# Transposing x one head at a time, 64 rows by 128 columns, in a Mamba2-style layer on one Trainium2 core

## The chip, the cores and the metric

The kernel runs on one core of one Trainium2 chip. The metric is the device time of one execution in microseconds (us). Before the change the median of three runs is 1818.03 us (1816.43 to 1820.84). The profile is of one more execution, which took 1820.69 us; its span, from the first to the last instruction, is 1818.9 us.

## The reference

One post-norm layer on 2 sequences of 512 tokens of width 512, in f32. What it computes, cut to the part that matters here:

```
proj = hidden @ in_proj_w.T                      # gate, xBC, dt
xBC  = silu(causal_conv4(xBC) + conv_b)          # x [tokens, 128 heads, 64], B and C [tokens, 8 groups, 128]
dt   = clip(softplus(dt + dt_bias), 0.001, 100)
cs   = cumsum(dt * A) within each chunk of 128 tokens
xdt  = x * dt[..., None]
Ydiag = einsum('bchls,bcshp->bclhp', (C @ B.T) * tril(exp(cs_l - cs_s)), xdt)
Yoff  = (C @ carried state) * exp(cs);   state = decay * state + B.T @ (xdt * decay_states)
y    = Ydiag + Yoff + x * D
out  = groupwise_rmsnorm(y * silu(gate)) * norm_w @ out_proj_w.T
x1   = layernorm(hidden + out);  result = layernorm(x1 + ffn(x1))
```

## The kernel before

The work of the scan is cut into `U` = 16 units (2 sequences times 8 groups of 16 heads), and each unit into `CPB` = 4 chunks of 128 tokens, so that there are 64 steps, numbered n, with u = n // 4 and q = n % 4. While step n runs the scan, the input projections, convolutions and gates of the next unit are worked in between (the "jobs" of `jobs_of`, matmuls at L1093 into three PSUM banks called `ring`). Every engine has its own written-out program for the whole kernel, in a fixed order, and the engines meet by semaphores alone. There is no scheduler or planner.

The convolution leaves x with channels on the partitions: `xc` holds, for a unit, 8 tiles of 128 channels (two heads of 64 channels each) by 512 tokens, and then one tile for B and one for C. The scan needs x with tokens on the partitions. So TensorE transposes, for each step, the 8 tiles of 128 channels by 128 tokens into `pA`, which is two PSUM banks of 512 floats (`x_by_token`, L1159). In each transpose a tile of x is the operand loaded into the array, and the 128 by 128 identity matrix (`ident`) streams through. VectorE then reads `pA`, multiplies by dt of each head, and writes `xdt` in SBUF (`scaled_x`, L825), 16 heads by 64.

Within a step TensorE's order is: a job; B by C and the transpose of B (L1202, L1203); for q > 0 the product of the carried state with C (L1208); more jobs; for q < 3 the new state (L1222); the norm sum and the output projection of the step before (L1148, L1136 to L1142); more jobs, at places that depend on q; the transposes of x of the NEXT step (L1159); and last the product of `xdt` with the score matrix `E` (L1244), which waits for `score_done`. The product at L1244 has 64-column weights, one head each. Heads alternate between the two halves of the array's columns, `pB[k % 2 * HD:...]`. A plain f32 matmul shows as two matmul instructions in the trace, and a transpose as one.

VectorE's part of a step ends with `scores` (L872, two halves), which multiplies `E` by the masked product of B and C and gives `score_done`. For q = 1 it first makes the low parts of the output weights (`scale_wo`, L920, 8 of them).

Of the kernel before, what the change touches and what calls it, by code (L numbers as in the profile page):

```python
# [9 lines left out]
ALU = mybir.AluOpType  # L10
# [3 lines left out]
P = 128  # L14
# [4 lines left out]
G, HG, HD = 8, 16, 64  # L19
NH = G * HG  # L20
GC = HG * HD
XT = GC // P
# [13 lines left out]
S_DT, S_DEC, S_CD, S_CS = range(NSTAT)  # L36
# [9 lines left out]
def build(nc, hid_t, hid_rows, w_pieces, w_dt, conv_wb, chan, dt_bias, w_out, ffn_gate, ffn_up, ffn_down,  # L46
          neg_heads, identity, tri, last_row, out, cs_rows, ecs_rows, stat_rows, sums):
    with ExitStack() as ctx:
        def sb(name, shape, dtype=F32):
            return ctx.enter_context(nc.sbuf_tensor(name, shape, dtype))  # L50
# [9 lines left out]
        def ps(name, n):  # L60
            return ctx.enter_context(nc.psum_tensor(name, [P, n], F32))
# [9 lines left out]
        xc = sb("xc", [P, 2, CT, S])  # L71
# [4 lines left out]
        xdt = sb("xdt", [P, HG, HD])  # L76
# [5 lines left out]
        gst = sb("gst", [P, 2, S_CS, CPB, HG])  # L82
# [3 lines left out]
        ident = sb("ident", [P, P])  # L86
# [11 lines left out]
        pA = ps("pA", 2 * 512)  # L98
# [111 lines left out]
        def kO(n):  # L210

            return 3 * (n // CPB) + max(n % CPB - 1, 0)

        def kS(n):

            return 3 * (n // CPB) + n % CPB
# [5 lines left out]
        def heads(col):  # L222
            return col.unsqueeze(2).broadcast_to((P, HG, HD))

        def hview(t):
            return t[:, 0:GC].rearrange("p (h d) -> p h d", h=HG)
# [40 lines left out]
        for n in range(NS):  # L267
            j = jobs_of(n)
            p = [("p", n - 1)] if n else []
# [11 lines left out]
        def cno(u, t):  # L281

            return u * CT + t + 1
# [488 lines left out]
        def _(dve):  # L772
# [44 lines left out]
            def scaled_x(n):  # L817
                u, q = divmod(n, CPB)
                if q == 0:
                    dve.wait_ge(gst_in[u % 2], 16 * (u // 2 + 1))  # L820
                dve.wait_ge(xt_mm, n + 1)
                if n:
                    dve.wait_ge(yd_mm, n)
                    dve.wait_ge(xds_done, kS(n))
                dve.tensor_tensor(xdt[:, :, :], hview(pA), heads(gst[:, u % 2, S_DT, q, :]), ALU.mult  # L825
                                  ).then_inc(xdt_done, 1)

            def finish_y(n):
# [155 lines left out]
            for n in range(NS):  # L984
                u, q = divmod(n, CPB)
                j = jobs_of(n)
                scaled_x(n)
                if n:
                    finish_y(n - 1)
# [70 lines left out]
        def _(pe):  # L1060
# [89 lines left out]
            def x_by_token(n):  # L1150
                u, q = divmod(n, CPB)
                if q == 0:
                    pe.wait_ge(conv_out, cno(u, XT - 1))
                    if n:
                        pe.wait_ge(yo_done, kO(n))
                else:
                    pe.wait_ge(st_done, kS(n))
                for t in range(XT):
                    mm = pe.transpose(pA[:, t * P:(t + 1) * P], xc[:, u % 2, t, q * P:(q + 1) * P], ident[:, :])  # L1159
                mm.then_inc(xt_mm, 1)  # L1160

            for h in range(2):
# [2 lines left out]
            for c in range(NCH):  # L1165
                for k in range(KT):
                    mm = pe.matmul(pA[:, c * P:(c + 1) * P], hid_raw[:, k, c * P:(c + 1) * P], w_dt_raw[:, k, :],
                                   start=(k == 0), stop=(k == KT - 1))
# [4 lines left out]
            for c in range(2):  # L1173
                mm = pe.matmul(pA[:, c * 512:(c + 1) * 512], triu[:, :], ez[:, c * 512:(c + 1) * 512],
                               start=True, stop=True)
# [3 lines left out]
            for c in range(2):  # L1179
                mm = pe.matmul(pB[:, c * 512:(c + 1) * 512], bT[:, :], csf[:, c * 512:(c + 1) * 512],  # L1180
                               start=True, stop=True)
            mm.then_inc(pre_pe, 1)
            for c in range(NCH):
                mm = pe.transpose(pA[:, c * P:(c + 1) * P], csf[:, c * P:(c + 1) * P], ident[:, :])
# [3 lines left out]
            pe.wait_ge(pre_dve, 11)  # L1188
            pe.wait_ge(pool_const, 3)
            x_by_token(0)  # L1190

            for n in range(NS):
                u, q = divmod(n, CPB)
# [10 lines left out]
                if q:  # L1204
                    pe.wait_ge(xdt_done, n + 1)
                    pe.wait_ge(st_done, kS(n))
                    for t in range(XT):
                        mm = pe.matmul(pA[:, t * P:(t + 1) * P],  # L1208
                                       prev[:, 2 * t:2 * t + 2, :].rearrange("p a b -> p (a b)"),
                                       x[:, XT + 1, :], start=True, stop=True)  # L1210
# [3 lines left out]
                if q < CPB - 1:  # L1214
# [6 lines left out]
                    for h in range(2):  # L1221
                        mm = pe.matmul(pA[:, h * 512:(h + 1) * 512], bT[:, :],  # L1222
                                       xds[:, h * HALF:(h + 1) * HALF, :].rearrange("p a b -> p (a b)"),
                                       start=True, stop=True)
# [9 lines left out]
                if n + 1 < NS:  # L1234
                    x_by_token(n + 1)
# [7 lines left out]
                for k in range(HG):  # L1243
                    mm = pe.matmul(pB[k % 2 * HD:(k % 2 + 1) * HD, k // 2 * P:(k // 2 + 1) * P],  # L1244
                                   xdt[:, k, :], E[:, n % 2, k, :], start=True, stop=True)
# [66 lines left out]
```

## Time and profile before

| what | value |
|---|---|
| median of 3 runs | 1818.03 us (1816.43 to 1820.84) |
| the profiled execution | 1820.69 us |
| its span | 1818.9 us |
| TensorE matmul (PE) busy | 1764.2 us, 97% |
| TensorE weight load (PEld) busy | 1415.5 us, 78% |
| VectorE (DVE) busy | 1345.5 us, 74% |
| ScalarE (ACT) busy | 1120.5 us, 62% |
| GpSimd (POOL) busy | 888.7 us, 49% |

How to read it: busy time is the union of the times in which an engine has an instruction running. For TensorE a matmul's recorded time covers its passage through the array, so consecutive matmuls overlap in the records, and a group's length is better read from where the next group starts. Weight loads are listed apart from matmuls, and run beside them. The span less PE's busy time is 54.7 us.

### The profile page before, as it was taken

To read this page: it belongs to the slowest core of one execution; us is meant where nothing else is said; L and a number is where in the kernel's file an instruction comes from. 1 tells how busy PE (TensorE), PEld (TensorE's weight loads), DVE (VectorE), ACT (ScalarE), POOL (GpSimd) and SP (SyncE) were. 2 spreads that over 40 slices of the span, in tenths; PEclk is the share of its full clock that TensorE was granted. 3 is DMA by queue.
4 is the path that set the end of the run, shared out by engine and by line. 5 is a ranking of instruction groups with operands and counts; after the bars stand their busy time and mean duration, and the time that the engine had idled before them with its cause. 6 is when DMAs were issued, how large, how long until landed. Compare 5 with 4: busy or idle time off the path is not lost. (4 is left out here: it accounts for less than half of the span.)

```text
span 1818.9 us, 25809 instructions
## 1 busy us (share of the span) xinstructions
PE 1764.2 (97%) x9648; PEld 1415.5 (78%) x9648; DVE 1345.5 (74%) x1624; ACT 1120.5 (62%) x1466; POOL 888.7 (49%) x643
## 2 busy tenths in 40 slices
PE   7889999999999999899999999999999999999998
PEld 6678888888878888778888887888888887786583
DVE  4678887888888988789887888888888888563112
ACT  4776757676766667576757576776667676551120
POOL 3345555554554656345555454555645454453140
PEclk9999999999999999999999999999999999899999
DMA  4733535353434435344735343434434343533130
GB/s 142 246 101 105 172 105 172 103 157 111 155 103 144 132 114 168 105 143 128 207 105 170 101 160 101 156 112 130 146 114 160 109 158 94 162 87 100 29 91 23
DMA packets 166524, 232.93 MB, mean 128 GB/s; under 512 B 26272, under 2 KB 98592, under 8 KB 166144
## 3 DMA queue, kind: packets, MB, share of 16 engines
q1 hardware_dynamic: 166400, 231.28, 41.5%
q8 instruction: 78, 1.28, 0.3%
q14 instruction: 46, 0.38, 0.1%
HBM read 224.94 MB, written 6.29 MB: 127 GB/s over the span
## 5 line engine op out<-in xcount | busy, mean ns | idle before, releaser
L1093 PE MATMUL ring<-hid,w 128*128 128x512 f32 (+1 forms) x3984 | 969.6, 398 | 12.1 <-DVE hid L1021 4.6
L1093 PEld LDWEIGHTS ring<-hid,w 128*128 128x128 f32 (+1 forms) x3984 | 742.5, 189 | 186.1 <-issue 27.1
L509 POOL TENSOR_TENSOR w<-w_room,w 128x512 fp32r<-128x512 f32 (+1 forms) x332 | 424.5, 1285 | 481.6 <-ACT w L616 480.4
L784 DVE SCALAR_TENSOR_TENSOR cacc<-ring,cpar,cacc 128x511 f32<-128x511 f32 (+2 forms) x480 | 358.9, 748 | 229.0 <-ACT cacc L626 215.4
L626 ACT ACTIVATE cacc<-ring,cpar 128x512 f32<-128x512 f32 x160 | 123.8, 774 | 228.2 <-PE ring L1093 221.3
L616 ACT ACTIVATE w<-w_room 128x512 fp32r<-128x512 f32 (+1 forms) x332 | 203.7, 620 | 13.1 <-DMA w_room<-ffn_up 6.5
L694 ACT ACTIVATE E<-E 128x1024 f32<-128x1024 f32 x128 | 135.2, 1056 | 102.5 <-DVE E L864 102.4
L634 ACT ACTIVATE xc<-cacc 128x512 f32<-128x512 f32 x160 | 101.0, 631 | 112.1 <-DVE cacc L784 110.2
L864 DVE TENSOR_TENSOR E<-E,pM 128x1024 f32<-128x1024 f32 x128 | 155.1, 1212 | 1.7
L545 POOL TENSOR_TENSOR yhl<-y,yhl 128x1024 fp32r<-128x1024 f32 x64 | 153.7, 2401 | 0.0
L872 DVE TENSOR_TENSOR E<-E,pM 128x1024 f32<-128x1024 f32 x128 | 149.8, 1211 | 0.0
L553 POOL TENSOR_TENSOR small<-small 128x1 f32<-128x1 f32 x64 | 35.2, 549 | 228.9 <-DVE small L904 228.9
L523 POOL TENSOR_TENSOR xD<-xc,chp 128x1024 f32<-128x1024 f32 x64 | 121.5, 1898 | 45.3 <-DVE pB L835 45.3
L531 POOL TENSOR_TENSOR xds<-xdt,gst 128x1024 f32<-128x1024 f32 x48 | 91.4, 1905 | 106.3 <-DVE xdt L825 106.3
L1244 PE MATMUL pB<-E,xdt 128*64 128x128 f32 x2048 | 125.9, 276 | 11.6 <-DVE E L872 11.6
L1136 PE MATMUL ring<-wo,yhl 128*128 128x512 f32 x512 | 134.2, 404 | 0.0
L700 ACT ACTIVATE E<-E 128x1024 f32<-128x1024 f32 x128 | 128.5, 1052 | 0.7
L1244 PEld LDWEIGHTS pB<-E,xdt 128*64 128x64 f32 x2048 | 110.5, 137 | 23.7 <-DVE E L872 15.4
L1142 PE MATMUL ring<-wo,yhl 128*128 128x512 f32 x512 | 126.6, 389 | 0.0
L1139 PE MATMUL ring<-wo,yhl 128*128 128x512 f32 x512 | 126.5, 389 | 0.0
L1139 PEld LDWEIGHTS ring<-wo,yhl 128*128 128x128 f32 x512 | 96.1, 188 | 20.0
L1142 PEld LDWEIGHTS ring<-wo,yhl 128*128 128x128 f32 x512 | 96.1, 188 | 20.0
(103 smaller groups left out, 2105.5 us busy)
## 6 DMA issues: line engine op xcount, KB each, us to landing
w_room<-w_pieces SPq DMA_DIRECT2D x288, 256.0 KB, 2.9
E<-cs_rows SPq DMA_DIRECT2D x128, 512.0 KB, 4.7
wo_room<-w_out SPq DMA_DIRECT2D x64, 512.0 KB, 5.4
ecsb<-ecs_rows SPq DMA_DIRECT2D x96, 256.0 KB, 4.3
w_room<-ffn_gate SPq DMA_DIRECT2D x20, 256.0 KB, 3.1
w_room<-ffn_up SPq DMA_DIRECT2D x20, 256.0 KB, 3.2
wo_room<-hid_t SPq DMA_DIRECT2D x2, 1024.0 KB, 6.2
acc<-hid_rows SPq DMA_DIRECT2D x8, 256.0 KB, 4.5
```

What stands on the lines that cost most here:

```text
L509: pool.tensor_tensor(w[:, k, 1, :, 0:r], w_room[:, k, 1, :, 0:r], w[:, k, 0, :, 0:r].bitcast(F32), ALU.subtract).then_inc(w_lo, 1)
L545: pool.tensor_tensor(yhl[:, 1, :, :], y[:, :, :], yhl[:, 0, :, :].bitcast(F32), ALU.subtract).then_inc(y_lo, 1)
L616: act.activation(w[:, k, 0, :, 0:r], w_room[:, k, 1, :, 0:r], ACT.Copy).then_inc(w_hi, 1)
L694: act.activation(ev, ev, ACT.Relu, scale=-1.0).then_inc(relu_done, 1)
L784: dve.scalar_tensor_tensor(out=o, in0=bank(job)[:, 0:S - d], scalar=cpar[:, u % 2, t, TAPS - 1 - d:TAPS - d], in1=o, op0=ALU.mult, op1=ALU ...
L864: dve.tensor_tensor(ev, ev, col.unsqueeze(2).broadcast_to((P, HALF, P)), ALU.subtract).then_inc(seg_done, 1)
L872: dve.tensor_tensor(ev, ev, cbm.unsqueeze(1).broadcast_to((P, HALF, P)), ALU.mult).then_inc(score_done, 1)
L1093: mm = pe.matmul(bank(job)[0:r, :], w[:, wslot(job), x, k, 0:r], hid[:, v, k, :], start=(i == 0), stop=(i == len(passes) - 1))
L1136: pe.matmul(bank(job)[:, :], yhl[:, 0, t, :], wo[:, 0, t, :], start=(t == 0), stop=False)
L1139: pe.matmul(bank(job)[:, :], yhl[:, 1, t, :], wo[:, 0, t, :], start=False, stop=False)
L1142: mm = pe.matmul(bank(job)[:, :], yhl[:, 0, t, :], wo[:, 1, t, :], start=False, stop=(t == XT - 1))
L1244: mm = pe.matmul(pB[k % 2 * HD:(k % 2 + 1) * HD, k // 2 * P:(k // 2 + 1) * P], xdt[:, k, :], E[:, n % 2, k, :], start=True, stop=True)
```

## The change

The transpose of x is done by head: for each of the 8 tiles there are two transposes, of 64 rows (one head's channels) by 128 columns (tokens). The first takes partitions 0 to 63 of `xc` and the upper left 64 by 64 corner of `ident`, the second partitions 64 to 127 and the lower right corner. Each gives 128 by 64 outputs. The first head of every tile goes to the first bank of `pA`, the second head to the second bank; before, the two heads of a tile lay side by side, four tiles to a bank. VectorE's multiply reads `pA` in the new order and writes `xdt` in the old one, so nothing else changes.

```diff
@@ scaled_x, VectorE
-                dve.tensor_tensor(xdt[:, :, :], hview(pA), heads(gst[:, u % 2, S_DT, q, :]), ALU.mult
+                by_pair = gst[:, u % 2, S_DT, q, :].rearrange("p (t r) -> p t r", r=2)
+                dve.tensor_tensor(xdt[:, :, :].rearrange("p (t r) d -> p t r d", r=2),
+                                  pA[:, :].rearrange("p (r t d) -> p t r d", r=2, t=XT),
+                                  by_pair.unsqueeze(3).broadcast_to((P, XT, 2, HD)), ALU.mult
                                   ).then_inc(xdt_done, 1)
@@ x_by_token, TensorE
                 for t in range(XT):
-                    mm = pe.transpose(pA[:, t * P:(t + 1) * P], xc[:, u % 2, t, q * P:(q + 1) * P], ident[:, :])
+                    for r in range(2):
+                        rows_of = slice(r * HD, (r + 1) * HD)
+                        mm = pe.transpose(pA[:, r * 512 + t * HD:r * 512 + (t + 1) * HD],
+                                          xc[rows_of, u % 2, t, q * P:(q + 1) * P], ident[rows_of, rows_of])
                 mm.then_inc(xt_mm, 1)
```

The order of TensorE's program before, around the end of a step with q = 3 and the first half of the next (names are out<-streamed operand, loaded operand; a plain f32 matmul is one row here though it is two instructions in the trace):

```order
L1093 MATMUL ring<-hid,w 128x512 x12
L1159 MATMUL pA<-ident,xc 128x128 x8
L1244 MATMUL pB<-E,xdt 64x128 x16
L1093 MATMUL ring<-hid,w 128x512 x12
L1202 MATMUL pM<-xc 128x128
L1203 MATMUL pM<-ident,xc 128x128
L1093 MATMUL ring<-hid,w 128x512 x24
```

The same place in TensorE's program after the change (line numbers have moved by 3 to 8):

```order
L1096 MATMUL ring<-hid,w 128x512 x12
L1166 MATMUL pA<-ident,xc 128x64 x16
L1252 MATMUL pB<-E,xdt 64x128 x16
L1096 MATMUL ring<-hid,w 128x512 x12
L1210 MATMUL pM<-xc 128x128
L1211 MATMUL pM<-ident,xc 128x128
L1096 MATMUL ring<-hid,w 128x512 x24
```

No instruction has changed its place: the block of 8 transposes of 128x128 is a block of 16 of 128x64, between the same neighbours and with the same waits. On the other engines the sequence is the same, and VectorE's multiply (L825, now L826) keeps its size.

## Rows read from the trace of the kernel before

**Rows 1.** The page: busy us (share of the span) and instructions of each engine.
```profile
PE 1764.2 (97%) x9648; PEld 1415.5 (78%) x9648; DVE 1345.5 (74%) x1624; ACT 1120.5 (62%) x1466; POOL 888.7 (49%) x643
```

**Rows 2.** Who waited for whom: engine, line, releaser: total us, times, longest.
```profile
ACT cacc L626 <- PE ring L1093: 221.3, 120, 5.8
...
PE pB L1244 <- DVE E L872: 11.6, 16, 0.8
...
PE ring L1093 <- DVE hid L1021: 4.6, 1, 4.6
...
PE pM L1202 <- DVE E L864: 2.3, 1, 2.3
```

**Rows 3.** The chain that ended last, one step's end: start us, us, what.
```profile
1569.77 0.87 PE pA L1159 x8
1570.64 1.90 PE pB L1244 x32
1572.54 5.67 PE ring L1093 x24
...
1578.54 1.79 PE pA L1208 x16
1580.33 5.49 PE ring L1093 x24
```

**Rows 4.** Groups by line and shape, TensorE: count | busy us, mean ns | idle before.
```profile
L1244 PE MATMUL pB<-E,xdt 128*64 128x128 f32 x2048 | 125.9, 276 | 11.6 <-DVE E L872 11.6
...
L1244 PEld LDWEIGHTS pB<-E,xdt 128*64 128x64 f32 x2048 | 110.5, 137 | 23.7 <-DVE E L872 15.4 <-issue 8.3
...
L1208 PEld LDWEIGHTS pA<-xc,prev 128*128 128x128 f32 x768 | 91.2, 195 | 3.8 <-DVE xdt L825 3.8
...
L1159 PE MATMUL pA<-ident,xc 128*128 128x128 f32 x512 | 66.4, 272 | 0.0
...
L1159 PEld LDWEIGHTS pA<-ident,xc 128*128 128x128 f32 x512 | 59.8, 140 | 8.3
```

**Rows 5.** TensorE in order of time, step n = 33 (q = 1): start us, us, what.
```profile
901.10 1.88 PE L1222 MATMUL pA<-xds,bT 128*128 128x512 f32 x4
...
911.27 1.04 PE L1159 MATMUL pA<-ident,xc 128*128 128x128 f32 x8
913.05 1.97 PE L1244 MATMUL pB<-E,xdt 128*64 128x128 f32 x32 [0.74 <-DVE E L872]
```

**Rows 6.** VectorE in order of time, the same step.
```profile
903.02 1.22 DVE L895 TENSOR_TENSOR prev<-prev,pA 128x1024 f32<-128x1024 f32 x1 [0.74 <-PE pA L1222]
904.16 1.21 DVE L864 TENSOR_TENSOR E<-E,pM 128x1024 f32<-128x1024 f32 x1
905.29 5.38 DVE L920 SCALAR_TENSOR_TENSOR wo<-wo_room,chp,wo 128x512 fp32r<-128x512 f32 x8
910.59 0.15 DVE L904 TENSOR_SCALAR small<-pB 128x1 f32<-128x1 f32 x1
910.66 2.34 DVE L872 TENSOR_TENSOR E<-E,pM 128x1024 f32<-128x1024 f32 x2
```

**Rows 7.** The next step, n = 34 (q = 2): VectorE's scores, then TensorE's end of the step.
```profile
930.98 2.34 DVE L872 TENSOR_TENSOR E<-E,pM 128x1024 f32<-128x1024 f32 x2
...
938.25 1.03 PE L1159 MATMUL pA<-ident,xc 128*128 128x128 f32 x8
939.21 1.97 PE L1244 MATMUL pB<-E,xdt 128*64 128x128 f32 x32
```

**Rows 8.** Groups by line and shape, VectorE.
```profile
L825 DVE TENSOR_TENSOR xdt<-pA,gst 128x1024 f32<-128x1024 f32 x64 | 77.9, 1217 | 24.5 <-issue 22.3 <-PE pB L1244 2.1
...
L961 DVE SCALAR_TENSOR_TENSOR E<-y,E 128x1024 f32<-128x1024 f32 x1 | 2.2, 2198 | 0.0
...
L976 DVE COPY wo_room<-pB 128x1024 f32<-128x1024 f32 x1 | 1.2, 1218 | 0.0
```

## The prediction

> **What bounds the kernel now.** I read the page's first part first: TensorE (PE) is busy 97% of the span, VectorE 74%, the others less [rows 1]. Only 54.7 us of the span are without a matmul, so a gain must come from making TensorE's own work shorter, and a loss on TensorE shows almost in full. The view of waits says the same: ScalarE waited 221.3 us for matmuls of L1093, while the waits of TensorE for others are small [rows 2]. One wait matters here, though: the product at L1244, which comes right behind the transposes, waited 16 times for VectorE's scores (L872), 11.6 us in all [rows 2]. In those steps time won in the transposes only lengthens that wait.
>
> Then I read the chain that ended last, because its pieces run from end to end and so give what a block takes on TensorE: 0.87 us for 8 transposes, which is 0.109 us each; 1.90 us for the 32 matmuls of L1244; 1.79 us for 16 of L1208, 0.112 us each [rows 3].
>
> **What the rows tell of a divided array.** L1244's matmuls stream the same 128 f32 columns as a transpose does, and one lasts as long (276 ns against 272) [rows 4]. At 0.109 us each, 32 would take 3.49 us; the chain has 1.90. So two run at a time: 16 pairs of 0.109 make 1.74 us, and 0.16 us are left. I read the 0.16 us as the price of going from the whole array to two column halves, since nothing else stands there. On the way back the 24 matmuls of L1093 take 5.67 us behind L1244 against 5.49 us elsewhere, 0.18 us more [rows 3]. So a change of the array's division costs about 0.16 to 0.18 us here, and two halves can work at once. These are column halves; row halves appear nowhere in this trace, and this is the open point of the forecast.
>
> **Transposes, removed and added.** Out go 8 transposes of 0.109 us, 0.87 us a block. In come 16 that stream 64 columns each, 0.055 us if the time goes with the columns (0.109/2). If the two heads of a tile run at once, as L1244's pairs do, a block is 8 pairs x 0.055 = 0.44 us, 0.43 us less. If each runs alone it is 16 x 0.055 = 0.87 us, no less. I take the pairs, because the form is the one that works at L1244, with rows for columns: two separate halves, and two separate banks for the results.
>
> **Division of the array, added.** Before, a step went whole, column halves, whole. Now it goes whole, row halves, column halves, whole: one change more per block. Cost from below 0 (the way from row to column halves may cost no more than from whole to column halves, and the way into row halves nothing); from above 0.16 + 0.18 = 0.34 us (each side of the new block at full price). I take one price, 0.16 us.
>
> **Weight loads.** They run beside the matmuls and are hidden so far, but there are now 16 in half the time. A load of 128 f32 columns is recorded with 195 ns (L1208), one of 64 columns with 137 (L1244) and a transpose's 128 columns with 140 [rows 4]. So 64 columns are worth 58 ns, a fixed part of 79 is left, and a transpose's load occupies its path for about 61 ns (an estimate: 140 - 79); the transposes' spacing of 109 ns is the upper bound. If the two heads' loads run together, 61 ns a pair stands beside 55 ns of streaming, and 8 pairs take at most 0.49 us in place of 0.44. One behind the other, the 16 loads take 0.98 us at 61 ns, and 1.74 at the bound of 109. I take them together, as at L1244, where two 64-column loads at 58 ns and their two matmuls fit in 0.109 us. The Trainium skill, in "TensorE: Matmul & The Clock Gate", LDWEIGHTS, says that a load takes columns / 1.2 ns, and that a 32-row load is no shorter than a 128-row one; by that rule a load of one head costs what a load of two did, 107 ns, as an estimate. The trace speaks for columns (195 against 137 ns) but shows a transpose's 128 columns shorter than the rule has them, and no run here shows a 64-row load. The same page, in its part on row and column tiling, has weight loads overlap when the row groups differ, and 3.07 times the speed from four row tiles; that speaks for pairs, and no run here shows it either.
>
> **The sum per block.** 0.87 - 0.44 - 0.16 = 0.27 us saved.
>
> **How many blocks count.** There are 64 (512 transposes / 8). The block before step 0 and those before the 16 waits of L1244 save nothing if VectorE isn't earlier too. It isn't: in step n = 33 VectorE's last wait for TensorE ends at 903.02 (for L1222), and from there VectorE works 9.9 us without a pause to 913.0, when L1244 may start; the transposes stand at 911.27, behind that point [rows 5, 6]. But the work that leads to L1222 does move up with the blocks before it, so the other three blocks of a unit pass on. There the scores are done early: in n = 34 at 933.3, and L1244 starts at 939.21, 5.9 us later [rows 7]. Two more blocks end in front of another wait of TensorE, the single ones of 4.6 us (L1093 for L1021) and 2.3 us (L1202) [rows 2], whose releasers don't hang on the transposes. So 64 - 1 - 16 - 2 = 45 blocks x 0.27 = 12.2 us.
>
> **VectorE's multiply.** L825 now reads pieces of 64 in turn from two banks. A copy out of PSUM in another order of its pieces (L976) takes 1218 ns for the same size, L825 itself 1217 [rows 8], so I take 0. From above, the slowest VectorE row of that size is 2198 ns (L961), 0.98 us more; in the steps with q = 1 the 0.74 us that VectorE idles before L895 [rows 6] would hide most of it, and 16 x 0.24 = 4 us would be left. Elsewhere the 5.9 us hide it. Below nothing there is no reason for a gain. Nobody waits for the transposes themselves: `scaled_x` also waits for L1244, which follows them.
>
> **From the profile to the median.** The profiled execution took 1820.69 us, 2.7 us (0.15%) above the median. 12.2 us off the median of 1818.0 is 1806 us.
>
> **The rivals.**
> A. No overlap: the halves stream or load one behind the other. 16 x 0.055 is the old 0.87, or 0.98 us if the loads set the pace, plus 0.16 for the division: 0.16 to 0.27 us lost, and 45 blocks x that is 7 to 12 us: 1825 to 1830 us, slower. It decides as soon as a pair takes over 0.089 us ((0.87 - 0.16)/8). For it: no row shows row halves at work together, and the loads at 61 ns are already longer than the streaming. Against it: L1244.
> B. The loads cost full price, 109 ns each, one behind the other: 1.74 + 0.16 - 0.87 = 1.03 us lost; 45 x 1.03 = 46 us, and in the 16 waiting steps what the wait of 0.74 us doesn't hide, 16 x 0.29 = 5 us: 1869 us. The Trainium skill's rule on loads (as above) would give 107 ns and nearly the same. Against it: the 140 ns record.
> C. Overlap, but the division costs twice: 0.87 - 0.44 - 0.34 = 0.09 us x 45 = 4 us: 1814 us, which can't be told from no change. For it: the block is short, and it now has a change on both sides. Against it: L1244 already paid for its side.
> D. Overlap and a free division: 0.43 x 45 = 19 us: 1799 us.
>
> **How the numbers follow.** A measurement of this kernel tells about 0.3% (5.5 us) from no change. Forecast (overlap, one price): 0.57, its own range 1801 to 1811. D: 0.06. C: 0.15. A: 0.16. B: 0.04. Other (VectorE's read, an unknown wait): 0.02. Faster by over 0.3% is the forecast, D and a little of C, 0.64. Slower is B, most of A (7 us is near the edge) and half of the other, 0.19. The rest, 0.17, is the same. The range reaches from D, 1799, through C into A, to 1828.
>
> **What would show it.** In the trace after, the two matmuls of a pair start a few ns apart, 1024 transposes in all, and the chain has 16 of them in 0.4 to 0.6 us (0.9 to 1.1 would be A, over 1.7 B). L1244 keeps about 1.9 us in the chain. If the division costs twice, the work behind or before the block is longer by another 0.16 us. The wait of L1244 for the scores grows from 11.6 us by 16 x 0.27 to about 16 us, and stays at 16 times. The multiply on VectorE keeps 1217 ns. The forecast is wrong if the block takes 0.7 us or more, or if the waits of TensorE for VectorE grow by more than those 4 us.

## The result, and the profile after

The changed kernel takes 1807.06 us (median of 6 runs, 1806.76 to 1807.6) against 1818.83 us for the kernel before on the same chip. The ratio is 0.9937, 95% interval 0.9925 to 0.995: faster by 0.63%, 11.8 us. The prediction said 1806.0.

First TensorE's own part. The page of the changed kernel, busy us (share of the span) and instructions:

```profile
PE 1747.2 (97%) x10160; PEld 1390.8 (77%) x10160; DVE 1344.3 (74%) x1624; ACT 1122.1 (62%) x1466; POOL 888.5 (49%) x643
```

There are 512 matmuls and 512 loads more than in [rows 1], and TensorE is 17.0 us less busy. The other engines do what they did. The span falls by 13.6 us (1818.9 to 1805.3), less than the 17.0, so some of the saved time has become idle time. These are single profiled executions, and that of the kernel before lay 2.7 us above its first median.

The chain that ended last, at the step's end that [rows 3] shows (start us, us, what):

```profile
1556.92 0.64 PE pA L1166 x16
1557.56 1.90 PE pB L1252 x32
1559.46 5.68 PE ring L1096 x24
```

The block of transposes takes 0.64 us in place of 0.87. Behind it nothing has changed: L1252 (L1244 before) has its 1.90 us, and the next 24 matmuls 5.68 us (5.67 before).

That two transposes run at a time can be seen at the start of the block in step n = 34, in what TensorE has running 0.01 us into it. The kernel before:

```profile
938.02 0.39 PE L1093 MATMUL ring<-hid,w 128*128 128x512 f32 x1
938.25 0.27 PE L1159 MATMUL pA<-ident,xc 128*128 128x128 f32 x1
```

and the kernel after:

```profile
930.86 0.39 PE L1096 MATMUL ring<-hid,w 128*128 128x512 f32 x1
931.18 0.28 PE L1166 MATMUL pA<-ident,xc 64*128 64x64 f32 x2
```

In all 512 pairs the two start 0 to 4 ns apart. The second pair of a block starts 0.114 us (median) after the first, each later one 0.062 us after the one ahead of it; before, single transposes were 0.109 us apart. And the block starts later: 0.32 us after the last matmul of L1096, where it was 0.23 us.

The groups by line and shape, count | busy us, mean ns | idle before:

```profile
L1252 PE MATMUL pB<-E,xdt 128*64 128x128 f32 x2048 | 125.9, 276 | 15.5 <-DVE E L875 15.5
...
L826 DVE TENSOR_TENSOR xdt<-pA,gst 128x1024 f32<-128x1024 f32 x64 | 77.9, 1217 | 24.0 <-issue 22.1 <-PE pB L1252 1.9
...
L1166 PE MATMUL pA<-ident,xc 64*128 64x64 f32 x1024 | 45.5, 229 | 0.0
L1166 PEld LDWEIGHTS pA<-ident,xc 64*128 64x128 f32 x1024 | 36.7, 139 | 22.5 <-issue 22.5
```

A transpose of 64 streamed columns lasts 229 ns (272 before), and its load 139 ns (140 before): halving the rows of a load has not shortened it. The idle time in front of the loads was 8.3 us [rows 4] and is 22.5 us now, 0.35 us for each of 64 blocks. The first load of the block in n = 34 started at 938.02 before, 0.23 us ahead of its matmul and beside the last one of L1093; now it starts at 931.18, together with its matmul:

```profile
938.02 0.47 PEld L1159 LDWEIGHTS pA<-ident,xc 128*128 128x128 f32 x3
```

```profile
931.18 0.20 PEld L1166 LDWEIGHTS pA<-ident,xc 64*128 64x128 f32 x4 [0.35 <-issue]
```

The first loads of a block no longer run beside the matmul before it. VectorE's multiply keeps its 1217 ns. L1252 waits 15.5 us for the scores (L875, L872 before), 3.9 us more than in [rows 2], and still 16 times, as the view of waits says:

```profile
PE pB L1252 <- DVE E L875: 15.5, 16, 1.0
```

TensorE in order of time in the same two steps as [rows 5, 7]. First the kernel before, the row ahead of the block that stands in [rows 7]:

```profile
932.80 5.60 PE L1093 MATMUL ring<-hid,w 128*128 128x512 f32 x24
```

and the kernel after:

```profile
893.90 1.88 PE L1230 MATMUL pA<-xds,bT 128*128 128x512 f32 x4
...
904.16 0.71 PE L1166 MATMUL pA<-ident,xc 64*128 64x64 f32 x16
905.86 1.97 PE L1252 MATMUL pB<-E,xdt 128*64 128x128 f32 x32 [0.98 <-DVE E L875]
...
925.65 5.60 PE L1096 MATMUL ring<-hid,w 128*128 128x512 f32 x24
931.18 0.71 PE L1166 MATMUL pA<-ident,xc 64*128 64x64 f32 x16
931.82 1.97 PE L1252 MATMUL pB<-E,xdt 128*64 128x128 f32 x32
```

Read from start to start. Before, the 24 matmuls and the 8 transposes took 939.21 - 932.80 = 6.41 us; after, with 16 transposes, 931.82 - 925.65 = 6.17 us. That is 0.24 us saved in the block (n = 34). In the step with q = 1 (n = 33) the product starts 905.86 - 893.90 = 11.96 us after L1230 (L1222 before), and before it was 913.05 - 901.10 = 11.95 us: it waits 0.98 us, not 0.74, and the step gains nothing. So it is over the whole trace: from the start of the last matmul ahead of the block to the start of the product, 47 blocks save 0.234 to 0.244 us each, 11.2 us together, and 16 blocks 5 ns at most.

### The profile page after: what moved, and what is told of

It is laid out like the page before. It is cut to its first block and busy times, and to the rows that moved or that the text cites. A ratio compares the mean times of both kernels' runs of the same rounds, so it can differ in the third digit from the quotient of the medians.

```text
span 1805.3 us, 26833 instructions
## 1 busy us (share of the span) xinstructions
PE 1747.2 (97%) x10160; PEld 1390.8 (77%) x10160; DVE 1344.3 (74%) x1624; ACT 1122.1 (62%) x1466; POOL 888.5 (49%) x643
## 5 line engine op out<-in xcount | busy, mean ns | idle before, releaser
L1096 PE MATMUL ring<-hid,w 128*128 128x512 f32 (+1 forms) x3984 | 966.7, 397 | 12.2 <-DVE hid L1024 4.9
L1096 PEld LDWEIGHTS ring<-hid,w 128*128 128x128 f32 (+1 forms) x3984 | 740.6, 189 | 185.7 <-issue 26.8
L616 ACT ACTIVATE w<-w_room 128x512 fp32r<-128x512 f32 (+1 forms) x332 | 203.9, 620 | 13.1 <-DMA w_room<-w_pieces 6.4
L875 DVE TENSOR_TENSOR E<-E,pM 128x1024 f32<-128x1024 f32 x128 | 149.8, 1211 | 0.0
L1252 PE MATMUL pB<-E,xdt 128*64 128x128 f32 x2048 | 125.9, 276 | 15.5 <-DVE E L875 15.5
L1252 PEld LDWEIGHTS pB<-E,xdt 128*64 128x64 f32 x2048 | 110.5, 137 | 21.2 <-DVE E L875 17.7
```

What stands on the lines that cost most here:

```text
L616: act.activation(w[:, k, 0, :, 0:r], w_room[:, k, 1, :, 0:r], ACT.Copy).then_inc(w_hi, 1)
L875: dve.tensor_tensor(ev, ev, cbm.unsqueeze(1).broadcast_to((P, HALF, P)), ALU.mult).then_inc(score_done, 1)
L1096: mm = pe.matmul(bank(job)[0:r, :], w[:, wslot(job), x, k, 0:r], hid[:, v, k, :], start=(i == 0), stop=(i == len(passes) - 1))
```

## The experiments

**The two halves one after the other.** Does the gain come from neighbours in different row halves, or from transposes that are simply half as long?

```diff
-                for t in range(XT):
-                    for r in range(2):
+                for r in range(2):
+                    for t in range(XT):
```

> The same 16 transposes of 64x128 with the same two changes of the array's division, but first the 8 of the upper row half and then the 8 of the lower. Theory 1 (the gain is that two neighbours in different row halves run at once): neighbours in one half follow one another at the 62 ns that a pair took in the changed kernel, so the block needs 16 x 0.062 = 0.99 us and the price of the division, against 0.87 us of the whole-array block: 45 counting blocks x about 0.26 us over the kernel before, 1829 to 1832 us, and starts 60 ns apart in the trace. Theory 2 (a transpose of 64 streamed columns is simply half as long, and the halves need not be neighbours): no different from the changed kernel, 1807 us.

Measured: 1821.36 us, 1.0016 times the kernel before (1.0007 to 1.0025): the gain is gone, but the loss is 3 us over the 1818.65 us of the kernel before beside it, and not 10 to 13. The chain shows the block:

```profile
1570.38 0.95 PE pA L1166 x16
1571.33 1.90 PE pB L1252 x32
```

0.95 us lies between the 0.64 of the changed kernel and the 1.1 that pure succession would need. Where the rest went, the two stretches of 0.31 us at the start of a block show. The columns are the stretch and its length in us, PE busy (x matmuls that run in the stretch), PEld busy (x loads), the granted clock as a share of full speed, DMA share, GB/s. The one with the halves in turn:

```profile
130.50:130.81 0.31, 0.25 (x4) 0.26 (x5) 1.00 0.00 0
130.81:131.12 0.31, 0.31 (x12) 0.31 (x11) 1.00 0.00 0
```

and the changed kernel:

```profile
129.30:129.61 0.31, 0.27 (x8) 0.27 (x10) 1.00 0.00 0
```

At the start 4 matmuls run where the changed kernel has 8: neighbours in one half follow one another. But in the second stretch there are 12. One half alone could show 9 there: the 4 that still run and 5 new ones at 62 ns. So the lower half has begun while the upper still had transposes to start. The starts agree: in all 64 blocks the sixth transpose starts 6 or 7 ns after the fifth, where the changed kernel has at least 60 ns between two of one half, so it belongs to the lower half, ahead of three upper ones that stand before it in the program. The expectation of pure succession was wrong in that; that it takes neighbours in different halves for the full gain is borne out.

**Two blocks in place of one.** What does a change of the array's division cost?

```diff
 # in the loop over the steps; x_by_token takes a range of tiles
-                run(j[4])
-                if n + 1 < NS:
-                    x_by_token(n + 1)
+                if q % 2 == 0:
+                    x_by_token(n + 1, range(0, XT // 2))
+                    run(j[4])
+                    x_by_token(n + 1, range(XT // 2, XT))
+                else:
+                    run(j[4])
+                    if n + 1 < NS:
+                        x_by_token(n + 1)
```

> In the steps with q = 0 and q = 2 the 16 transposes are cut into two blocks of 8, one before and one behind the last job of the step (12 whole-array matmuls of L1093's kind). All work is that of the changed kernel; 31 blocks get two more changes of the array's division (row halves to whole, whole to row halves). Theory 1 (a change of division costs 0.16 to 0.18 us): 31 x 0.34 = 10.5 us more than the changed kernel, 1817 to 1818 us. Theory 2 (what stood beside L1244 was the price of its column halves or of its wait, and row halves are free to enter and leave): 1807 to 1808 us.

Measured: 1820.17 us, 1.0013 times the kernel before (1.0004 to 1.0022). That is 13.1 us more than the changed kernel; expected were 10.5, and 0 or 1 by the other theory. TensorE in order of time, the end of n = 34:

```profile
932.40 2.88 PE L1096 MATMUL ring<-hid,w 128*128 128x512 f32 x12
935.21 0.46 PE L1168 MATMUL pA<-ident,xc 64*128 64x64 f32 x8
935.60 3.04 PE L1096 MATMUL ring<-hid,w 128*128 128x512 f32 x12
938.57 0.46 PE L1168 MATMUL pA<-ident,xc 64*128 64x64 f32 x8
938.96 1.97 PE L1260 MATMUL pB<-E,xdt 128*64 128x128 f32 x32
```

From 932.40 to 938.96 are 6.56 us for the same 24 matmuls and 16 transposes that take 6.17 us in the changed kernel. Two more changes of division cost 0.39 us, 0.2 us each on average; 31 blocks are cut, and 31 x 0.39 = 12.1 us. The 1 us that is left has not been followed up. So the division is not free, and it alone eats the gain if the block is cut in two.

No run cuts a block of whole-array transposes in two, so what cutting alone costs was not measured. The traces suggest that it is little: in the kernel before, a block starts 0.230 us after the start of the last matmul of L1093, where two of a series are 0.227 us apart, and the changed kernel has 0.319. On the way out, the second matmul of L1093 starts 0.34 us after the whole-array transpose of L1203; behind the row halves of this run it is 0.49 us.

**By head only where the product waits.** Do the blocks in front of the 16 waits count?

```diff
 # in x_by_token; scaled_x has the same branch
+                if q != 2:
+                    for t in range(XT):
+                        mm = pe.transpose(pA[:, t * P:(t + 1) * P], xc[:, u % 2, t, q * P:(q + 1) * P], ident[:, :])
+                    mm.then_inc(xt_mm, 1)
+                    return
```

> Only the blocks in front of the waiting matmuls (the transposes done in steps with q = 1, 16 of 64) are done by head; the other 48 are those of the kernel before. Theory 1 (in these steps the scores of VectorE set when the next product starts, so the time saved only lengthens the wait): no change against the kernel before, 1818 to 1819 us, and the wait for the scores grows from 11.6 us by 16 x 0.23 to about 15.4 us. Theory 2 (every block counts alike): a quarter of the 11.8 us, 1815.9 us.

Measured: 1818.1 us, 1.0002 times the kernel before (0.9993 to 1.0011): the same, as theory 1 said. A quarter of the gain would be a ratio of 0.9984, outside the interval. TensorE's waits:

```profile
PE pB L1261 <- DVE E L879: 15.3, 16, 1.0
```

15.4 us were expected, and 15.3 came: what these 16 blocks save is found again, whole, in the wait.

**More work ahead of the wait.** If the wait is there because TensorE has too little to do ahead of that product, moving one gate projection there removes it.

```diff
-                g = [[0, 1], [2, 3, 4], [5, 6], [7]][q]
+                g = [[0, 1], [2, 3, 4, 5], [6], [7]][q]
                 if q == 1:
-                    kinds = [("c", c[0]), ("g", g[0]), ("g", g[1]), ("g", g[2])]
+                    kinds = [("c", c[0]), ("g", g[0]), ("g", g[1]), ("g", g[2]), ("g", g[3])]
+                elif q == 2:
+                    parts = [[("c", u + 1, c[0])], [("g", u + 1, g[0])], [("c", u + 1, c[1])], [],
+                             [("c", u + 1, c[2])]]
+                    return parts
```

> The changed kernel, and one gate projection (12 matmuls, 2.7 us) moved from the step with q = 2 to the step with q = 1, where it stands ahead of the transposes; the work is the same. Theory 1 (the 16 waits for the scores, 15.5 us, are there because TensorE has too little work ahead of that product in these steps): the wait of 1.0 us goes in 15 units and all blocks count, about 15 us less than the changed kernel, 1791 to 1794 us, and the waits for the scores fall to 1 or 2 us. Theory 2 (VectorE then becomes late in the next step, since it keeps the same work and has less of TensorE's time to do it in): the wait moves to the step with q = 2, 1805 to 1808 us.

Measured, on the changed kernel: 1792.57 us, 0.9851 times the kernel before (0.9836 to 0.9867). This beats both kernels: it is 26.9 us under the 1819.46 us that the kernel before took beside it, where the changed kernel was 11.8 us under, so the move gives about 15 us more, as theory 1 said. The group of the product, where [rows 4] has 11.6 us of idle time:

```profile
L1256 PE MATMUL pB<-E,xdt 128*64 128x128 f32 x2048 | 125.9, 276 | 0.7 <-DVE E L879 0.7
```

The wait is gone, and hasn't moved to the next step. The other run has the same move on the whole-array transposes:

> The kernel before (whole-array transposes) with the same gate projection moved. Theory 1 (blocks in front of the waits saved nothing, and with the wait gone they do): the kernel falls by the wait of 11.6 us to about 1807 us, and the transposes by head are then worth 61 x 0.23 = 14 us (this run less the run with both). Theory 2 (the transposes are worth the same 11.8 us wherever the waits are): the difference of the two runs is 11 to 12 us.

Measured: 1805.17 us, 0.9922 times the kernel before (0.9909 to 0.9934), with the wait at

```profile
L1248 PE MATMUL pB<-E,xdt 128*64 128x128 f32 x2048 | 125.9, 276 | 0.4 <-DVE E L876 0.4
```

Theory 1 had about 1807 us here; the 2 us below it were not followed up. With the wait gone, the transposes by head are worth 1805.17 - 1792.57 = 12.6 us. The two theories had 14 and 11 to 12, and the intervals of the two ratios, each 2 to 3 us wide, don't tell them apart by the times. The third experiment has settled that point by itself.

## Why the prediction was right

**Row halves work at once.** This was the open point, and I took it over from the column halves of L1244. It holds: pairs start 0 to 4 ns apart, and the block takes 0.64 us, a little over the 0.4 to 0.6 us named, and well short of the 0.9 of rival A. With the halves in turn the gain is gone.

**A pair's time.** Forecast 0.055 us, set by streaming, with 0.061 named for the case that the loads set the pace. The upper end came: 0.062 us from pair to pair, 8 x 0.062 = 0.50 us. The load is recorded with 139 ns, as it was, so the estimate of 61 ns for its share stands unchanged and fits; but no run here varied the load alone, so that the loads set the pace is argued and not shown. Rival B is out: loads at 109 ns one behind the other would have made 1.74 us. The Trainium skill's sentence in "TensorE: Matmul & The Clock Gate", LDWEIGHTS, that rows don't shorten a load agrees with the trace (139 ns for 64 rows, 140 for 128); its columns / 1.2 ns, 107 ns for 128 columns, does not fit a transpose whose pairs follow one another every 62 ns. Here the measurement decides.

**The price of the division.** Forecast one change more, 0.16 us. What is left of the block's 0.64 us is 0.14 us, and the starts show where it lies: 0.09 us before the first pair (0.319 us for 0.230) and 0.05 us between the first and the second (0.114 us for 0.062). The way on into the column halves has kept its price: the product starts 0.153 us after the last pair and 0.203 us after the last whole-array transpose, 0.09 us more than 0.062 and 0.109. So it is one price more, neither the two of rival C (0.09 us saved per block) nor the none of rival D (0.43). A way back from row halves to the whole array, which only the second experiment has, costs more: of its 0.39 us, 0.14 us for the way in leave about 0.25 us.

**Which blocks count.** Forecast 45 of 64, those of the steps that wait left out. The third experiment shows the left-out ones at nothing, and the wait grew from 11.6 to 15.5 us (forecast: about 16). VectorE's stretch without a pause, 9.9 us in the forecast, is 9.98 us by its rows. In the trace 47 blocks save in their place: the 45 and the two that the forecast took to end in front of single waits, which are 4.9 us (4.6 before) and 2.3 us as before.

**The sum.** A block saves 0.24 us and not 0.27: the pairs are 0.06 us dearer in all than forecast, the division 0.02 us cheaper. 45 x 0.24 = 10.8 us, and 11.2 us for the 47, against 11.8 measured, with an interval of 9 to 13.6 us (0.9925 and 0.995 of 1818.8). That the forecast of 12.2 us came out so near owes something to luck, then: two errors of size went opposite ways, and what they left lies within the interval.

**VectorE's multiply** was put at no cost and has 1217 ns before and after.

## What to carry to other kernels

Two transposes that use only half of the array's rows each can run at once if they stand next to each other in the program in different halves (plain matmuls were not tried in row halves). Each change of the array's division costs 0.14 to 0.25 us here, so a block must be long enough (8 pairs here), and it should not be cut by work on the whole array. Before counting a saving on the busiest engine, look for the steps in which it waits: what is saved in front of a wait is lost, and moving work into that wait can be worth more (about 15 us here) than the saving itself (11.8 us).

## What was unexpected of the hardware

With all upper-half transposes ahead of the lower-half ones in the program, the lower half started before the upper was through: the block took 0.95 us, where 16 x 0.062 and 0.14 for the division would be 1.13. TensorE started lower-half transposes ahead of three upper-half ones that stood before them in its program; how far ahead it can reach was not tried. Further, a weight load of 64 rows by 128 columns is recorded with the same 139 ns as one of 128 rows with 140.
